# A decoder kernel on one Trainium2 core: two of the eight roundings of attention weights per tile go from VectorE to GpSimd

## The chip, the core and the metric

The kernel runs on one core of one Trainium2 chip, in one launch. The metric is the time of the launch in microseconds (us); the median of three runs of the kernel before is 1367.86 us (1361.7 to 1369.36). A core has a TensorE (PE in the profile) for matrix products, VectorE (DVE), ScalarE (ACT), GpSimd (POOL) and SyncE (SP). Each engine works through its own list of instructions in order; they wait for each other by semaphores.

## The reference, cut to what matters

Two decoder layers work on 8 sequences of 256 rows, 256 wide (2048 rows in all). Each layer has a self attention, a cross attention to a context of 512 rows and a mixture of experts, each added to `x` after a layer norm. The change lies in the cross attention of the second layer, which imitates 8-bit numbers:

```python
q = (x @ Wq + bq).reshape(1, B * N, H, hd)            # H = 16 heads of 16
k, v = kv[:, :, 0], kv[:, :, 1]                       # 512 keys, all sequences see all
q = fq_sym(q * scale, axis=-1); k = fq_sym(k, axis=-1); v = fq_sym(v, axis=2)
attn = softmax(einsum('bhqd,bhkd->bhqk', q, k))
attn = clip(round(attn / s), 0, 255) * s              # s = max(attn over the keys) / 255
out = einsum('bhqk,bhkd->bhqd', attn, v)
x = x + out @ Wp + bp
```

After it come a layer norm, the router of the second mixture of experts and the experts.

## The kernel before, in words

The 2048 rows are 16 tiles `t` of 128 rows, one row on each partition. `class Cross1` treats one tile in 16 units, one per head `h`; a unit's scores are 128 x 512 (rows by keys), one bank of PSUM. A pair `n = 8 t + h // 2` is two heads, and its weights are 128 x 1024. The methods `tensor`, `vector`, `scalar` and `gpsimd` write out each engine's list by hand: each is a loop over slots `i`, one slot for each unit, and a piece of unit `i - k` is issued in slot `i` (software pipelining). In slot `i`:

- PE: the turn of pair `i // 2 - 4` (four 128 x 128 transposes, `pe_turn`, L1768), then the scores of unit `i` (`pe_scores`, L1762), which wait until the exponential of unit `i - 4` has freed one of four banks. The products with the values (L1781) come a little later.
- DVE: the row maximum of unit `i - 1` (`dve_max`, L1855, from PSUM), and in each odd slot the rounding of pair `i // 2 - 2` (`dve_round`, L1860). Between them stand pieces of other work: the query of the next tile (L1836 to L1851), the layer norms (L264 to L280), the choice of experts (L1269 to L1307).
- POOL: the bias of the exponential for unit `i - 1` (`pool_nb`, L1951: one number per row, the maximum times the row's scale, plus log 255). In some slots also the copy of the query (L1946), `x + bp` (L1967), the power of a layer norm (L273), and, in every even slot while there are any, an indirect DMA that scatters rows to the experts (L1511). Eight of these follow each pair of tiles from the second pair on: five from slot h = 6 of an odd tile to h = 14, and three up to h = 4 of the even tile after it.
- ACT: the turned weights copied out of PSUM (`act_turn`, L1922), then the exponential of unit `i - 2` (`act_exp`, L1917), which also sums the row.

One rounding is this, from f32 to bf16, where MAGIC is 12582912.0 (1.5 times 2 to the 23rd, so that adding it rounds to a whole number):

```python
q.e.tensor_scalar(self.ei[n % 2], self.ee[n % 3], MAGIC, MAGIC + 256.0, ALU.add, ALU.subtract)
```

There are three buffers of exponentials (`ee`) and two of rounded weights (`ei`). Earlier in the program, `kv_pool` prepares the keys on POOL during the second self attention; L1664 there is the same kind of instruction as the rounding, an addition and a subtraction of MAGIC, over 128 x 256 f32, and L1667 is a minimum and a maximum over the same shape. `up(name, ...)` counts a semaphore up and `at(name, ...)` gives the count that belongs to an event.

Of the kernel before, what the change touches and what calls it, by code (L numbers as in the profile page):

```python
# [10 lines left out]
ALU = mybir.AluOpType  # L11
# [133 lines left out]
def decoder(nc, I, out):  # L145
    with ExitStack() as ctx:
# [950 lines left out]
        class Experts:  # L1097
# [417 lines left out]
            def gpsimd(self, q):  # L1515
                L, K = self.L, self.K
                steps(self.rows_out, self.K - 1 if L else 0)
                ln_pow(q, self.ln, B - 1)
                steps(self.rows_out, 99)
                steps([self.pool_scatter(q, B - 1)], 99)  # L1520
                if L == 0:
                    q.wait_ge(*self.base())
                    q.e.memset(kM, 0.0).then_inc(*up("kM0"))
                    for t in range(T):
                        q.wait_ge(at("x_c0", t), at("w_xa", "r"), at("xn", 2, t))
                        q.e.tensor_tensor(x[:, t, :], x[:, t, :], b_m0, ALU.add).then_inc(*up("x_b0", t))
                for n in range(self.NT):
                    q.wait_ge(at(self.y_by(n), L, n), at("place", L, n, 1))
                    q.e.indirect_dma_start(YS[L], bass.IndirectOffsetOnAxis(ap=self.dst[n % self.NY], axis=0),  # L1529
                                           self.YB[n % self.NY], None).then_inc(*landing(f"st{n % self.NY}", L, n))  # L1530
# [43 lines left out]
        def kv_tensor(q, ring):  # L1574
            for c in range(4):
                bk, free = banks.take(ring, ("kv", c), [("kv_f", c)])
                q.wait_ge(at("w_cr1", "bp"), at("w_xa", "r"), *free)
                pair_mms(q, PS[bk][:, :], [(ctxT[:, k, 128 * c:128 * c + 128], wkv[:, k, :]) for k in range(2)]).then_inc(*up("kv", c))
                yield
                yield  # L1580
                bk, free = banks.take(ring, ("kv_v", c), [("kv_vT", c)])
                q.wait_ge(at("kv_f", c), *free)
                for m in range(2):
                    mm = q.e.transpose(PS[bk][:, 128 * m:128 * m + 128], kv_f[:, 256 + 128 * m:384 + 128 * m], idf[:, :])
                mm.then_inc(*up("kv_v", c))
                for _ in range(12):
                    yield
                bk, free = banks.take(ring, ("kv_k", c), [("kv_kM", c, 1)])
                q.wait_ge(at("kv_3", c), *free)
                for g in range(8):  # L1590
                    mm = q.e.transpose(PB[bk][:, 128 * g:128 * g + 128], K3[:, 2 * g:2 * g + 2, :].rearrange("p h c -> p (h c)"), idb[:, :])
                mm.then_inc(*up("kv_k", c))
                yield
            for _ in range(6):
                yield
            bk, free = banks.take(ring, ("kv_q",), [("kv_Vq",)])
            q.wait_ge(at("kv_q8"), *free)
            for c in range(4):

                keys = vq[:, :, 256 * (c // 2):256 * (c // 2) + 256].rearrange("p m (n o) -> p m o n", o=2)  # L1600
                for m in range(2):
                    mm = q.e.transpose(PB[bk][:, 256 * c + 128 * m:256 * c + 128 * m + 128], keys[:, m, c % 2, :], idb[:, :])
            mm.then_inc(*up("kv_q"))

        def kv_vector(q):
            e = q.e
            q.wait_ge(*kv_base())
            e.memset(K3, 0.0).then_inc(*q.step())
            for c in range(4):
                q.wait_ge(at("kv", c), at("w_cr1", "bp"), at("kv_v", c - 1), q.chain())  # L1610
                e.tensor_tensor(kv_f, PS[banks.of["kv", c]][:, :], bkv, ALU.add).then_inc(*up("kv_f", c))
                yield
                yield
                q.wait_ge(at("kv_f", c))
                e.tensor_reduce(kv_am, heads(kv_f[:, 0:256], 16), AX, ALU.max, apply_absolute_value=True).then_inc(*q.step())
                yield
                q.wait_ge(q.chain())
                e.tensor_scalar(kv_s, kv_am, 1.0 / 127.0, 1e-8, ALU.mult, ALU.max).then_inc(*q.step())
                yield
                q.wait_ge(q.chain())  # L1620
                e.reciprocal(kv_r, kv_s).then_inc(*up("kv_r", c))
                for _ in range(10):
                    yield
                for o in range(2):
                    q.wait_ge(at("kv_k", c), at("kM0"))
                    e.tensor_copy(kM[64 * o:64 * o + 64, o::2, 128 * c:128 * c + 128],
                                  PB[banks.of["kv_k", c]][64 * o:64 * o + 64, :].rearrange("p (g n) -> p g n", g=8)).then_inc(*up("kv_kM", c, o))
                yield
            q.wait_ge(at("kv_vT", 3))
            e.tensor_reduce(sv[:, 0:2], vT, AX, ALU.max, apply_absolute_value=True).then_inc(*q.step())  # L1630
            yield
            q.wait_ge(q.chain())
            e.tensor_scalar(sv[:, 0:2], sv[:, 0:2], 1.0 / 127.0, 1e-8, ALU.mult, ALU.max).then_inc(*q.step())
            yield
            q.wait_ge(q.chain())
            e.reciprocal(sv[:, 2:4], sv[:, 0:2]).then_inc(*q.step())
            yield
            q.wait_ge(q.chain())
            for m in range(2):
                e.tensor_scalar(vT[:, m, :], vT[:, m, :], sv[:, 2 + m:3 + m], None, ALU.mult).then_inc(*q.step())  # L1640
            yield
            q.wait_ge(q.chain())
            for m in range(2):
                e.tensor_scalar(vT[:, m, :], vT[:, m, :], MAGIC, MAGIC, ALU.add, ALU.subtract).then_inc(*q.step())
            yield
            q.wait_ge(q.chain())
            e.tensor_scalar(vq, vT, 127.0, -127.0, ALU.min, ALU.max).then_inc(*up("kv_q8"))
            yield
            q.wait_ge(at("kv_q"))
            e.tensor_copy(Vq, PB[banks.of[("kv_q",)]].rearrange("p (c n) -> p c n", c=4)).then_inc(*up("kv_Vq"))  # L1650

        def kv_pool(q):
# [4 lines left out]
            for c in range(4):  # L1657
# [21 lines left out]
                e.tensor_copy(K3[:, :, 16:32], k3).then_inc(*q.step())  # L1679
                yield  # L1680
                q.wait_ge(q.chain())
                e.tensor_tensor(K3[:, :, 32:48], k3, K3[:, :, 16:32], ALU.subtract).then_inc(*up("kv_3", c))
                for _ in range(3):
                    yield

# [18 lines left out]
        class Cross1:  # L1704
# [53 lines left out]

            def pe_scores(self, q, t, h):
                bk, free = banks.take(self.r2, ("c1_s", t, h), [("c1_exp", t, h)])  # L1760
                q.wait_ge(at("c1_q3", t), at("kv_kM", 3, 1), at("kM0"), *free)
                q.e.matmul(PS[bk][:, :], self.q3T[t % 2][:, h // 2, :], kM[:, h, :], start=True, stop=True).then_inc(*up("c1_s", t, h))  # L1762

            def pe_turn(self, q, n):
                bk, free = banks.take(self.r3, ("c1_at", n), [("c1_aT", n)])
                q.wait_ge(at("c1_ei", n), *free)
                for c in range(4):
                    mm = q.e.transpose(PS[bk][:, 128 * c:128 * c + 128], self.eiw[n % 2][:, 128 * c:128 * c + 128], idf[:, :])  # L1768
                mm.then_inc(*up("c1_at", n))
# [84 lines left out]
                q.wait_ge(at("c1_s", t, h), at("c1_nb", t - 1, h), *ends(4))  # L1854
                q.e.tensor_reduce(self.mm[:, h:h + 1], PS[banks.of["c1_s", t, h]][:, :], AX, ALU.max, negate=True).then_inc(*up("c1_mx", t, h))  # L1855

            def dve_round(self, q, n):

                q.wait_ge(at("c1_exp", *self.unit(2 * n + 1)), at("c1_at", n - 2))
                q.e.tensor_scalar(self.ei[n % 2], self.ee[n % 3], MAGIC, MAGIC + 256.0, ALU.add, ALU.subtract).then_inc(*up("c1_ei", n))  # L1860

            def dve_on(self, q, t):
                q.wait_ge(at("c1_rs", t), at("c1_pv", 8 * t + 7), at("c1_ot", t - 1))
# [2 lines left out]
            def vector(self, q):  # L1866
# [12 lines left out]
                for i, (t, h) in enumerate(self.rounds):  # L1879
                    if 1 <= i < self.N + 1:  # L1880
                        self.dve_max(q, *self.unit(i - 1))
                    if 5 <= i < self.N + 5 and i % 2:
                        self.dve_round(q, i // 2 - 2)
                    if h == 7 and 2 <= t < T + 2:
                        q.wait_ge(at("c1_o", t - 2), at("c1_xb", t - 2))
                        e.tensor_tensor(x[:, t - 2, :], x[:, t - 2, :], PS[banks.of["c1_o", t - 2]][:, 0:256], ALU.add).then_inc(*up("x_c1", t - 2))
# [26 lines left out]

            def act_exp(self, q, t, h):
                n = H * t + h
                q.wait_ge(at("c1_nb", t, h), at("c1_ei", n // 2 - 3), at("c1_rs", t - 2))
                q.e.activation(self.ee[n // 2 % 3][:, 512 * (h % 2):512 * (h % 2) + 512], PS[banks.of["c1_s", t, h]][:, :], ACT.Exp, bias=self.nb[:, h:h + 1],  # L1917
                               scale=self.sq[t % 2][:, h:h + 1], accum_out=self.se[t % 2][:, h:h + 1]).then_inc(*up("c1_exp", t, h))

# [34 lines left out]
            def gpsimd(self, q):  # L1954
# [3 lines left out]
                for i, (t, h) in enumerate(self.rounds):  # L1958
                    if 1 <= i < self.N + 1:
                        self.pool_nb(q, *self.unit(i - 1))  # L1960
                    if h == 10 and self.ln5(t) is not None:
                        ln_pow(q, 5, self.ln5(t))
                    if h == 10 and t + 1 < T:
# [222 lines left out]
```

## Time and profile before

| what | value |
|---|---|
| median of three runs | 1367.86 us |
| the profiled execution, its own time | 1366.42 us |
| its span, first to last instruction | 1364.3 us |
| granted TensorE clock, mean | 0.916 of full speed |
| second cross attention | from about 781 us to about 1108 us of the span |

The profile is one execution. Its times are from the start of the span; 2.1 us of the execution's time lie outside it. A row of a group of instructions gives its line, engine, operation, what it writes from what it reads, the count, then the busy time and the mean time of one instruction, then how long the engine was idle just before them and what ended the idle time. "TENSOR_SCALAR work<-work 128x1024 bf16<-128x1024 f32" is the rounding.

### The profile page before, as it was taken

The numbers are of one execution on the slowest core, as the hardware profiler recorded it, in microseconds if no ns is written. First come the engines' busy times: TensorE is split into PE (matmuls) and PEld (weight loads), VectorE is DVE, ScalarE is ACT, GpSimd is POOL, SyncE is SP. The second block draws the span as 40 slices with busy tenths as digits, with TensorE's granted clock in tenths as the row PEclk, the third lists the DMA queues.
The fourth block names the chain that finished last, engine by engine and source line by source line (L and its number), as shares of the span: only waits on it lengthen the run. The fifth ranks groups of instructions, "written<-read, shape, count | busy, mean of one in ns | idle before, by whom it ended". The sixth has DMA issues, their size and how long they took to land.

```text
span 1364.3 us, 24773 instructions
## 1 busy us (share of the span) xinstructions
PE 1140.4 (84%) x7640; PEld 809.8 (59%) x7679; DVE 898.8 (66%) x2501; ACT 632.9 (46%) x1432; POOL 577.2 (42%) x886
## 2 busy tenths in 40 slices
PE   3699989994999999668887677877777778999988
PEld 2577767772566666446665345655555554788755
DVE  5576764774432333388877399999999864656657
ACT  3165654331211111225554498988889851433300
POOL 6143542248211111125565354466655653455500
PEclk8799999995999999879898789888889778999989
DMA  5866735013111111265441300000000014455454
GB/s 146 199 202 157 198 106 175 27 48 110 52 47 47 47 42 44 79 176 152 120 127 33 125 4 1 6 29 33 29 18 29 25 40 136 128 161 157 146 180 144
DMA packets 75805, 127.10 MB, mean 93 GB/s; under 512 B 11703, under 2 KB 59063, under 8 KB 72279
## 3 DMA queue, kind: packets, MB, share of 16 engines
q1 hardware_dynamic: 62142, 95.13, 25.3%
q0 software_dynamic: 10272, 28.39, 5.7%
q10 hardware_dynamic: 3264, 2.01, 0.5%
q8 instruction: 65, 1.06, 0.3%
q14 instruction: 62, 0.51, 0.1%
HBM read 76.97 MB, written 48.13 MB: 92 GB/s over the span
## 4 chain that ended last, share of the span: by engine, by line
PE 56%; issue 12%; ACT 9%; POOL 9%; DVE 6%; DMA 5%; SPq 2%; ACTq 1%; POOLq 0%; DVEq 0%
PE ps L228 17%; PE ps L1173 15%; PE ps L1190 7%; ACT work L1917 6%; POOL work L1951 3%; PE ps L482 3%; POOL xs_scratch L1511 2%; PE ps L1182 2%; PE ps L1158 2%; DMA W<-work 2%; PE ps L495 1%; PE ps L464 1%; DVE work L608 1%; DMA W<-q_parts 1%; PE ps L508 1%
## 5 line engine op out<-in xcount | busy, mean ns | idle before, releaser
L1173 PE MATMUL ps<-W,work 128*128 x628 | 227.5, 495 | 1.6 <-issue 1.4
L1917 ACT ACTIVATE work<-ps,work 128x512 f32<-128x512 f32 x256 | 205.1, 821 | 40.4 <-POOL work L1951 39.1
L1529 POOL DMA_INDIRECT ys_scratch<-work x118 | 113.1, 958 | 260.2 <-DVE work L1373 113.4
L1855 DVE TENSOR_REDUCE work<-ps 128x1 f32<-128x512 f32 x256 | 172.7, 681 | 14.3 <-PE ps L1762 8.1
L1423 DVE TENSOR_TENSOR work<-work,ps 128x128 f32<-128x128 f32 (+1 forms) x118 | 49.7, 421 | 199.2 <-ACT work L1492 198.6
L608 DVE TENSOR_REDUCE work<-ps 128x2 f32<-128x512 f32 (+1 forms) x192 | 127.2, 685 | 71.4 <-PE ps L464 70.2
L787 POOL TENSOR_SCALAR_AFFINE_SELECT work<-work 128x256 f32<-128x256 f32 (+1 forms) x192 | 92.6, 485 | 157.5 <-ACT work L721 156.4
L1951 POOL TENSOR_SCALAR work<-work 128x1 f32<-128x1 f32 x256 | 99.8, 390 | 128.3 <-DVE work L1855 113.0
L1173 PEld LDWEIGHTS ps<-W,work 128*128 128x128 f32 x628 | 110.9, 191 | 68.9 <-issue 63.1
L721 ACT ACTIVATE work<-ps 128x512 f32<-128x512 f32 x192 | 110.6, 599 | 66.6 <-PE ps L482 66.0
L1492 ACT ACTIVATE work<-ps 128x128 f32<-128x128 f32 (+1 forms) x118 | 45.3, 384 | 164.7 <-PE ps L1173 164.7
L1190 PE MATMUL ps<-W,work 128*128 x470 | 121.1, 380 | 0.0
L1762 PE MATMUL ps<-SM,work 128*128 128x512 bf16 x217 | 90.9, 421 | 31.9 <-ACT work L1917 28.8
L1768 PE MATMUL ps<-idf,work 128*128 128x128 f32 x512 | 88.1, 300 | 18.8 <-ACT work L1922 16.6
L1860 DVE TENSOR_SCALAR work<-work 128x1024 bf16<-128x1024 f32 x128 | 93.5, 731 | 3.8 <-ACT work L1917 3.3
L482 PE MATMUL ps<-W 104*128 104x256 bf16 (+1 forms) x512 | 76.1, 258 | 21.8 <-DMA W<-work 14.3
L273 POOL TENSOR_TENSOR rstd<-ve,columns 128x2 f32<-128x2 f32 x48 | 36.7, 764 | 129.3 <-DVE ve L269 128.2
L1190 PEld LDWEIGHTS ps<-W,work 128*128 128x128 f32 x470 | 80.2, 190 | 12.1 <-issue 0.3
L1768 PEld LDWEIGHTS ps<-idf,work 128*128 128x128 f32 x512 | 64.8, 155 | 37.9 <-issue 24.0
L1488 ACT COPY work<-ps 128x256 f32<-128x256 f32 x118 | 44.1, 374 | 85.1 <-PE ps L1158 84.6
L464 PE MATMUL ps<-W 126*128 126x128 bf16 x512 | 71.3, 237 | 13.1 <-DMA W<-q_parts 13.0
L1922 ACT COPY work<-ps 128x512 f32<-128x512 f32 x128 | 79.8, 624 | 5.0 <-PE ps L1768 5.0
(261 smaller groups left out, 2398.9 us busy)
## 6 DMA issues: line engine op xcount, KB each, us to landing
work<-xs_scratch SPq DMA_DIRECT2D x79, 132.0 KB, 2.2
W<-ys_scratch SPq DMA_DIRECT2D x16, 512.0 KB, 3.8
q_parts<-work SPq DMA_DIRECT2D x48, 128.0 KB, 1.9
W<-in_w_in SPq DMA_DIRECT2D x6, 1024.0 KB, 11.2
W<-q_parts SPq DMA_DIRECT2D x15, 384.0 KB
work<-xs_scratch SPq DMA_DIRECT2D x39, 130.0 KB, 2.1
W<-k_parts SPq DMA_DIRECT2D x8, 512.0 KB
W<-in_w_out SPq DMA_DIRECT2D x1, 4096.0 KB, 18.9
```

The lines of the kernel that those rows point to most:

```text
L228: mm = q.e.matmul(out_, l, r, start=start and i == 0, stop=i == n - 1, skip_group_check=True)
L482: mm = q.e.matmul(PS[bk][:, w * i:w * i + w], ks[0:NM, h // self.per, 128 * kt:128 * kt + 128], qs[0:NM, h, 256 - w:256], start=i == 0, st ...
L608: q.e.tensor_reduce(self.m[:, j, h0:h0 + n], ov, AX, ALU.max).then_inc(*up("mx", L, b, u))
L721: q.e.activation(self.pt(b, g, kind), PS[banks.of["ps2", L, b, g, kind]][:, :], ACT.Exp, scale=0.25).then_inc(*up("exp", L, b, g, kind))
L1173: mm = q.e.matmul(PS[bks[c]][:, 0:N], self.XT[s % 2][:, k, :], w[:, k, bass.ds(regs[s] + 512 * c if c else regs[s], N)], start=k == 0, sto ...
L1190: mm = q.e.matmul(PS[bk][:, 0:256], self.UT[s % 2][:, 128 * c:128 * c + 128], w[:, bass.ds(regs[s] + 256 * c if c else regs[s], 256)], sta ...
L1529: q.e.indirect_dma_start(YS[L], bass.IndirectOffsetOnAxis(ap=self.dst[n % self.NY], axis=0), self.YB[n % self.NY], None).then_inc(*landing ...
L1768: mm = q.e.transpose(PS[bk][:, 128 * c:128 * c + 128], self.eiw[n % 2][:, 128 * c:128 * c + 128], idf[:, :])
L1855: q.e.tensor_reduce(self.mm[:, h:h + 1], PS[banks.of["c1_s", t, h]][:, :], AX, ALU.max, negate=True).then_inc(*up("c1_mx", t, h))
L1860: q.e.tensor_scalar(self.ei[n % 2], self.ee[n % 3], MAGIC, MAGIC + 256.0, ALU.add, ALU.subtract).then_inc(*up("c1_ei", n))
L1917: q.e.activation(self.ee[n // 2 % 3][:, 512 * (h % 2):512 * (h % 2) + 512], PS[banks.of["c1_s", t, h]][:, :], ACT.Exp, bias=self.nb[:, h:h ...
L1951: q.e.tensor_scalar(self.nb[:, h:h + 1], self.mm[:, h:h + 1], self.sq[t % 2][:, h:h + 1], LN255, ALU.mult, ALU.add).then_inc(*up("c1_nb", ...
```

## The change

In every eight pairs of a tile, those with `n % 4 == 1` are rounded on POOL, the others on DVE as before; that is 2 of 8 in a tile and 32 of 128 in all. `round_by` gives a pair's counter (`c1_eg` for POOL's, `c1_ei` for DVE's), and the waits of the turn and of the exponential go to the counter of the pair that they mean. POOL issues its roundings in the same slots as DVE would have (h = 7 and h = 15), after the bias of that slot. For the new counter a semaphore is given up: `kM0` and `kv_3`, both counted by POOL, become one, `kv_p`.

```diff
-                q.wait_ge(at("c1_ei", n), *free)
+                q.wait_ge(self.rounded(n), *free)
...
-            def dve_round(self, q, n):
-
-                q.wait_ge(at("c1_exp", *self.unit(2 * n + 1)), at("c1_at", n - 2))
-                q.e.tensor_scalar(self.ei[n % 2], self.ee[n % 3], MAGIC, MAGIC + 256.0, ALU.add, ALU.subtract).then_inc(*up("c1_ei", n))
+            def round_by(self, n):
+                return "c1_eg" if n % 4 == 1 else "c1_ei"
+
+            def rounded(self, n):
+                return at(self.round_by(n), n) if n >= 0 else None
+
+            def round(self, q, n, by):
+
+                if self.round_by(n) == by:
+                    q.wait_ge(at("c1_exp", *self.unit(2 * n + 1)), at("c1_at", n - 2))
+                    q.e.tensor_scalar(self.ei[n % 2], self.ee[n % 3], MAGIC, MAGIC + 256.0, ALU.add, ALU.subtract).then_inc(*up(by, n))
...
                     if 5 <= i < self.N + 5 and i % 2:
-                        self.dve_round(q, i // 2 - 2)
+                        self.round(q, i // 2 - 2, "c1_ei")
...
             def act_exp(self, q, t, h):
                 n = H * t + h
-                q.wait_ge(at("c1_nb", t, h), at("c1_ei", n // 2 - 3), at("c1_rs", t - 2))
+                q.wait_ge(at("c1_nb", t, h), self.rounded(n // 2 - 3), at("c1_rs", t - 2))
...
                     if 1 <= i < self.N + 1:
                         self.pool_nb(q, *self.unit(i - 1))
+                    if 5 <= i < self.N + 5 and i % 2:
+                        self.round(q, i // 2 - 2, "c1_eg")
```

The other edits only rename `kM0` to `kv_p, zero` and `kv_3` to `kv_p, k3` where they are counted and waited for.

## Rows read from the trace of the kernel before

**Rows 1.** The page's busy times of all engines over the span.
```profile
PE 1140.4 (84%) x7640; PEld 809.8 (59%) x7679; DVE 898.8 (66%) x2501; ACT 632.9 (46%) x1432; POOL 577.2 (42%) x886
```
**Rows 2.** Busy time by stretch; columns PE, PEld, DVE, ACT, POOL, clock, DMA, GB/s.
```profile
985.00:1005.00 20.00, 15.79 (x146) 11.67 (x148) 19.27 (x49) 18.60 (x46) 10.79 (x22) 0.91 0.06 22
```
**Rows 3.** Groups by line and shape, 790 to 1170 us.
```profile
L1917 ACT ACTIVATE work<-ps,work 128x512 f32<-128x512 f32 x249 | 199.7, 822 | 37.2 <-POOL work L1951 36.0
L1855 DVE TENSOR_REDUCE work<-ps 128x1 f32<-128x512 f32 x248 | 167.2, 681 | 9.3 <-PE ps L1762 6.9 <-remote 1.4 <-issue 0.2
L1951 POOL TENSOR_SCALAR work<-work 128x1 f32<-128x1 f32 x248 | 96.6, 390 | 119.6 <-DVE work L1855 104.3 <-ACT work L1917 5.7
L1860 DVE TENSOR_SCALAR work<-work 128x1024 bf16<-128x1024 f32 x126 | 92.2, 732 | 3.8 <-ACT work L1917 3.3
L1762 PE MATMUL ps<-SM,work 128*128 128x512 bf16 x208 | 86.5, 416 | 29.8 <-ACT work L1917 26.7
```
**Rows 4.** Waits, 790 to 1170 us: total, times, longest.
```profile
POOL work L1951 <- DVE work L1855: 104.3, 134, 1.8
ACT work L1917 <- POOL work L1951: 36.0, 52, 2.1
```
**Rows 5.** POOL's one-input instructions, whole span: ns min/median/max, first and last start.
```profile
L1664 POOL TENSOR_SCALAR W<-W x4: 1069/1158/1171, 631.6 to 723.8; 128x256 f32<-128x256 f32 x4
L1667 POOL TENSOR_SCALAR W<-W x4: 399/399/400, 633.2 to 726.0; 128x256 f32<-128x256 f32 x4
L1946 POOL TENSOR_SCALAR work<-work x16: 816/826/1060, 776.9 to 1080.2; 128x768 bf16<-128x768 f32 x16
L1951 POOL TENSOR_SCALAR work<-work x256: 254/265/883, 781.4 to 1107.1; 128x1 f32<-128x1 f32 x128
```
**Rows 6.** Instructions in order of time (start, us), three pairs on POOL and DVE.
```profile
723.51 1.29 DVE L608 TENSOR_REDUCE work<-ps 128x2 f32<-128x512 f32 x2 [0.20 <-PE ps L464]
723.82 1.07 POOL L1664 TENSOR_SCALAR W<-W 128x256 f32<-128x256 f32 x1
...
975.30 0.82 POOL L1946 TENSOR_SCALAR work<-work 128x768 bf16<-128x768 f32 x1
975.53 1.14 DVE L1860 TENSOR_SCALAR work<-work 128x1024 bf16<-128x1024 f32 x1
...
630.34 1.15 POOL L793 TENSOR_TENSOR work<-aux,work 128x512 bf16<-128x512 f32 x1
630.44 1.09 DVE L618 CAST work<-work 128x32 bf16<-128x32 f32 x1
```
**Rows 7.** Order of time on POOL: biases beside the slots h = 7 and 15.
```profile
970.37 0.65 POOL L1951 TENSOR_SCALAR work<-work 128x1 f32<-128x1 f32 x2
974.24 0.27 POOL L1951 TENSOR_SCALAR work<-work 128x1 f32<-128x1 f32 x1 [1.32 <-DVE work L1855]
983.43 0.61 POOL L1951 TENSOR_SCALAR work<-work 128x1 f32<-128x1 f32 x2
991.68 0.63 POOL L1951 TENSOR_SCALAR work<-work 128x1 f32<-128x1 f32 x1 [0.91 <-DVE work L1855]
1001.86 0.64 POOL L1951 TENSOR_SCALAR work<-work 128x1 f32<-128x1 f32 x1 [0.61 <-DVE work L1855]
```
**Rows 8.** Order of time on DVE: roundings and maxima after those biases.
```profile
972.03 0.77 DVE L1860 TENSOR_SCALAR work<-work 128x1024 bf16<-128x1024 f32 x1
983.91 0.68 DVE L1860 TENSOR_SCALAR work<-work 128x1024 bf16<-128x1024 f32 x1
986.95 0.67 DVE L1855 TENSOR_REDUCE work<-ps 128x1 f32<-128x512 f32 x1
995.00 0.68 DVE L1860 TENSOR_SCALAR work<-work 128x1024 bf16<-128x1024 f32 x1
1003.68 0.69 DVE L1860 TENSOR_SCALAR work<-work 128x1024 bf16<-128x1024 f32 x1
1006.83 0.69 DVE L1855 TENSOR_REDUCE work<-ps 128x1 f32<-128x512 f32 x1
```

More of the change, by code:

```diff
@@ L1522, in gpsimd @@
                     q.wait_ge(*self.base())
-                    q.e.memset(kM, 0.0).then_inc(*up("kM0"))
+                    q.e.memset(kM, 0.0).then_inc(*up("kv_p", "zero"))
                     for t in range(T):
@@ L1588, in kv_tensor @@
                 bk, free = banks.take(ring, ("kv_k", c), [("kv_kM", c, 1)])
-                q.wait_ge(at("kv_3", c), *free)
+                q.wait_ge(at("kv_p", "k3", c), *free)
                 for g in range(8):
@@ L1624, in kv_vector @@
                 for o in range(2):
-                    q.wait_ge(at("kv_k", c), at("kM0"))
+                    q.wait_ge(at("kv_k", c), at("kv_p", "zero"))
                     e.tensor_copy(kM[64 * o:64 * o + 64, o::2, 128 * c:128 * c + 128],
@@ L1681, in kv_pool @@
                 q.wait_ge(q.chain())
-                e.tensor_tensor(K3[:, :, 32:48], k3, K3[:, :, 16:32], ALU.subtract).then_inc(*up("kv_3", c))
+                e.tensor_tensor(K3[:, :, 32:48], k3, K3[:, :, 16:32], ALU.subtract).then_inc(*up("kv_p", "k3", c))
                 for _ in range(3):
@@ L1760, in pe_scores @@
                 bk, free = banks.take(self.r2, ("c1_s", t, h), [("c1_exp", t, h)])
-                q.wait_ge(at("c1_q3", t), at("kv_kM", 3, 1), at("kM0"), *free)
+                q.wait_ge(at("c1_q3", t), at("kv_kM", 3, 1), at("kv_p", "zero"), *free)
                 q.e.matmul(PS[bk][:, :], self.q3T[t % 2][:, h // 2, :], kM[:, h, :], start=True, stop=True).then_inc(*up("c1_s", t, h))
```

## The prediction, made before the changed kernel was timed

> **What bounds the kernel now.** The busy times of the page come first: PE 84% and DVE 66% of the span [rows 1]. They are means over stages, and the change lies in one stage, so the next view is busy time by stretch. In a stretch of the second cross attention DVE is busy 19.27 of 20 us, ACT 18.60, PE 15.79 and POOL 10.79 [rows 2]. The groups of that stage say who is late: DVE's maxima waited 9.3 us in all in some 330 us and its roundings 3.8 us, while ACT's exponentials waited 37.2 us, 36.0 of them for POOL's bias [rows 3]. The waits carry it one step back: POOL's bias waited 104.3 us for DVE's maximum [rows 4]. So DVE sets the pace, the chain being maximum, bias, exponential, and ACT is close behind. POOL looks half idle, but it stands between DVE and ACT, and whatever it does first delays a bias.
>
> **What one rounding costs on DVE.** 0.68 us [rows 8], mean 0.732 with those that were held up [rows 3]; 32 go, at most 32 x 0.68 = 21.8 us.
>
> **What one rounding costs on POOL.** The trace has no 128 x 1024 one there, so I bound it. Lower end: the same shape grows as a minimum and maximum do, 0.399 us at 256 elements and 0.826 at 768 [rows 5], which is 0.83 ns per element, so 1.04 us at 1024. Upper end: L1664 is this very pair of operations (add MAGIC, subtract MAGIC) at 256 elements and takes 1.158 us, 2.9 times L1667 of the same shape; four of them are 4.63 us. Is the 1.158 perhaps a collision with DVE? No: the shortest of the four, 1.07 us, ran while DVE was only in a reduction from PSUM [rows 6]. Is it a fixed surcharge? The bias, also a one-input two-operation instruction with an addition, but of one element, takes 0.254 us at its shortest [rows 5], so whatever is fixed fits in that. The rest, 1.158 - 0.254 = 0.904 us, belongs to 256 elements; four times that and the start are 0.254 + 3.62 = 3.87 us at 1024. I take **3.87 us** (from the shortest L1664, 1.069, it would be 3.5), since that row is the nearest in its operations, and keep 1.04 and 4.63.
>
> The Trainium skill, GPSIMD Engine Reference, "7. Performance pitfalls for Q7 kernels", says that an fp32 chain in which each step needs the last costs 4 cycles per element. An estimate by it is 1024 x 4 / 1.2 GHz = 3.4 us, or 3.7 with the start; by that the sum below would be some 5 us smaller. The same reference, "4.1 Engine selection", calls one-input work on GpSimd roughly line rate; that is my rival A, and the trace speaks against it only by the four rows of L1664.
>
> **What it holds up.** POOL is in order. The rounding stands behind the bias of unit h = 6 (or 14), and behind it are the bias of the next unit, then all later biases, and the scatters, which nobody in the stage waits for. Waits of the rounding itself cost nothing: the exponential it needs belongs to a unit three before the bias just done. There are two gates, both counted from the end E of that bias; the rounding ends at E + 3.87 + 0.1 for the handovers = E + 3.97.
>
> Gate 1, DVE's next rounding. A DVE instruction in its fast two-port form does not run beside a POOL instruction: L1860 at 975.53 took 1.14 us and ended 0.55 us after POOL's L1946 did; a cast of only 32 columns took 1.09 us and ended just behind POOL's L793 [rows 6]. So DVE's rounding in slot h = 9 (or 1) starts no earlier than E + 3.97, and all maxima behind it wait.
>
> Gate 2, the loop through ACT. The next bias (0.27), its exponential (0.82), the scores of the unit four later, which need its bank (0.42) [rows 3, 5], and three handovers of some 0.1, an estimate, put the maximum of the unit four later at no earlier than E + 3.97 + 1.8 = E + 5.77.
>
> **The sum.** Four roundings in two tiles, read at 970 to 1008 us. Each delay is against the start that DVE had before; DVE has nearly no idle time in which to catch up, so a delay stays.
>
> 1. Odd tile, h = 7. The first of two biases at 970.37 ends at 970.70 [rows 7]. Gate 1: 974.67 against 972.03 [rows 8], +2.64. POOL's own queue gives the same: between this bias and that of unit 14 it waited for DVE once, 1.32 us [rows 7], and 3.97 - 1.32 = 2.65.
> 2. Odd tile, h = 15. E = 983.74 [rows 7]. DVE's next rounding stood at 983.91 [rows 8] and is 0.6 us earlier without the one moved, so it gets in first or nearly so. I let gate 2 decide: 989.51 against the maximum at 986.95 [rows 8], +2.56. (Where POOL gets in first, gate 1 makes it 987.71 - 983.91 = +3.80.)
> 3. Even tile, h = 7. The bias at 991.68 took 0.63 us, not 0.27, since DVE's rounding ran before it; that goes, so E = 991.68 + 0.63 - 0.36 = 991.95 [rows 7]. Gate 1: 995.92 against 995.00 [rows 8], +0.92.
> 4. Even tile, h = 15. E = 1001.86 + 0.28 = 1002.14 [rows 7]. Gate 1: 1006.11 against 1003.68 [rows 8], +2.43; gate 2 gives 1007.91 - 1006.83 = +1.08, and the later wins.
>
> Together +8.55 us in two tiles, x 8 = +68.4 us. DVE's relief is inside this: it is spent on arriving early at a gate. The first tiles, in which no scatters run, and the last round are counted like the rest. The semaphore edits cost nothing: the merged counter is counted by one engine in the order of its program, and as many waits are issued as before. PE's turn waits for the rounding too, but exactly as long as the bias behind it. After the stage everything moves back as a whole. Sum: 1366.42 + 68.4 = 1434.8 us against the profiled execution; the median of the runs is 1.4 us above that one, so I say 1435 us.
>
> **The rivals.**
>
> A, rounding at line rate (faster). POOL takes 1.04 us. Then gate 1 opens before DVE comes in items 3 and 4 and, with 1.14 against a gap of 1.32 us, in item 1, so DVE keeps its 0.68; in item 2 gate 2 opens at 983.74 + 1.14 + 1.8 = 986.68, 0.27 before the maximum, worth about 0.2. Total 24 x 0.68 + 8 x 0.2 = 17.9 us, 1366.4 - 17.9 = 1348.5 us. ACT has 37.2 us of waiting to give [rows 3], so it does not cap this. It decides from about 1.8 us per rounding downward. For it: three of four rows of POOL's one-input work. Against it: the only row with these operations. 9%.
>
> B, a fixed surcharge (no change). The excess of L1664 over L1667, 0.76 us, is paid once: 1.04 + 0.76 = 1.80 us. Items 1 and 2 lose 0.6 and 0.5 us, items 3 and 4 gain about 0.7 and 0.3: 1366.4 + 8 x 0.1 = 1367 us. Against it the bias at 0.254. 5%.
>
> C, the port does not hold DVE for the whole rounding (slower, less). Long POOL work and fast DVE work might share. Then only POOL's queue and gate 2 count: 2.65 + 2.56 + 0 + 1.08 = 6.29 in two tiles, +50 us, 1417 us; with a rounding of 3.5 us it is 1405. Against it are the two collisions in rows 6. 18%.
>
> D, the rounding is proportional, 4.63 us (slower, more). 0.76 x 32 = 24 us more: 1459 us, and 1469 where POOL also gets in first in item 2. 18%.
>
> That the change does not do what it says is hard to see here: 32 pairs fall on POOL by a plain rule.
>
> **How the numbers follow.** My forecast (3.5 to 3.9 us per rounding, DVE held at the port) has 50%: 1423 to 1445 us. Of A and B, 14% together, nothing reaches 1395. The range that leaves out these and a tail of D is 1395 to 1465 us. Faster by over 0.5% (below 1361, about what a measurement can tell from no change) is A with a part of B: 10%. Within 0.5%: 4%. Slower: forecast, C and D, 86%.
>
> **What would show it.** In the changed profile: L1866 or so on POOL, 32 times, at 3.5 to 3.9 us each (A: about 1.0, B: 1.8, D: 4.6). 96 roundings left on DVE, with 24 or so of them 2 us and longer, ending just behind POOL's (C: none over 1.3 us). DVE's share in the stage falls from 96% to about 80%, and ACT's waits for POOL's bias grow from 36 us to about 100. The longest single wait is some 3 us, once per POOL rounding. Two tiles take 50 us and not 41.7. I would be wrong if the rounding is below 2 us, or if the exponentials run far enough behind the biases that a bias 4 us late is not missed: ACT is 93% busy, and a reader who trusts that more than the gates would expect the loss to be a few us.

## The result: slower, 1445.3 us

| | us |
|---|---|
| before, median of 4 runs | 1368.6 (1361.7 to 1375.8) |
| changed kernel, median of 4 runs | 1445.3 (1439.1 to 1448.2) |
| ratio, with its 95% interval | 1.055 (1.049 to 1.062) |
| span of the profiled execution, before and after | 1364.3 and 1437.1, +72.8 |

The forecast was 1435 us, range 1395 to 1465. The busy times of the page after, for [rows 1]:

```profile
PE 1170.8 (81%) x7679; PEld 827.6 (58%) x7679; DVE 897.9 (62%) x2469; ACT 634.9 (44%) x1432; POOL 682.1 (47%) x918
```

POOL has 105 us more work, and DVE almost as much as before, 0.9 us less in all, with 32 instructions fewer. (The groups of [rows 3] start at 790 us; the ones below cover the whole stage, so compare means there and not totals.) The groups of the stage in the changed kernel, the waits, and the stage as one stretch (columns as in [rows 2]):

```profile
L1924 ACT ACTIVATE work<-ps,work 128x512 f32<-128x512 f32 x256 | 201.4, 794 | 100.3 <-POOL work L1958 100.1
L1855 DVE TENSOR_REDUCE work<-ps 128x1 f32<-128x512 f32 x256 | 174.3, 683 | 85.2 <-PE ps L1762 84.6 <-issue 0.2
L1762 PE MATMUL ps<-SM,work 128*128 128x512 bf16 x256 | 119.8, 477 | 17.6 <-ACT work L1924 14.6 <-ACT work L1919 1.1
L1867 POOL TENSOR_SCALAR work<-work 128x1024 bf16<-128x1024 f32 x32 | 119.6, 3736 | 2.7
L1867 DVE TENSOR_SCALAR work<-work 128x1024 bf16<-128x1024 f32 x96 | 72.4, 754 | 6.3 <-ACT work L1924 6.3
```
```profile
ACT work L1924 <- POOL work L1958: 100.1, 67, 3.2
PE ps L1768 <- POOL work L1867: 85.2, 32, 5.4
DVE work L1855 <- PE ps L1762: 84.6, 76, 4.5
```
```profile
781.10:1184.00 402.90, 285.96 (x2197) 196.41 (x2196) 309.05 (x683) 290.08 (x686) 292.15 (x378) 0.79 0.05 18
```

The same stretch of the kernel before:

```profile
781.70:1109.50 327.80, 252.69 (x2166) 177.48 (x2202) 310.87 (x716) 287.90 (x687) 187.95 (x346) 0.87 0.07 24
```

A rounding on POOL takes 3.74 us in the mean. The stage is 75.1 us longer (402.9 - 327.8), so the whole loss of the profiled execution (72.8 us) lies in it. ACT does the same work in both, 288 and 290 us; its waits for a bias rose from 39.1 to 100.1 us. DVE's share fell from 95% of the stage to 77%, but its busy time hardly fell, 310.87 to 309.05 us, though 32 roundings are gone from its list. TensorE's granted clock in the stage fell from 0.87 to 0.79 with its busy share (77% to 71%), and the scores took 0.48 us, not 0.42.

One rounding, in an odd tile, slot h = 7, in order of time (POOL, ACT, PE and DVE; some pieces left out):

```profile
1007.67 0.35 POOL L1958 TENSOR_SCALAR work<-work 128x1 f32<-128x1 f32 x1
...
1008.05 0.78 ACT L1924 ACTIVATE work<-ps,work 128x512 f32<-128x512 f32 x1 [0.55 <-POOL work L1958]
1008.11 3.65 POOL L1867 TENSOR_SCALAR work<-work 128x1024 bf16<-128x1024 f32 x1
...
1009.06 0.68 DVE L1867 TENSOR_SCALAR work<-work 128x1024 bf16<-128x1024 f32 x1
...
1011.81 1.12 PE L1768 MATMUL ps<-idf,work 128*128 128x128 f32 x4 [4.33 <-POOL work L1867]
1011.84 0.27 POOL L1958 TENSOR_SCALAR work<-work 128x1 f32<-128x1 f32 x1
1012.14 0.78 ACT L1924 ACTIVATE work<-ps,work 128x512 f32<-128x512 f32 x1 [3.22 <-POOL work L1958]
...
1012.71 1.06 PE L1762 MATMUL ps<-SM,work 128*128 128x512 bf16 x2
1013.39 0.69 DVE L1855 TENSOR_REDUCE work<-ps 128x1 f32<-128x512 f32 x1 [1.41 <-PE ps L1762]
```

The reader is to see three things. The bias behind the rounding comes 3.8 us after the one ahead of it, and ACT stands still for 3.22 us. PE stands 4.33 us in front of the turn. And DVE's own rounding at 1009.06, which began 0.95 us into POOL's, takes its plain 0.68 us: the port did not hold this one.

### The profile page after: what moved, and what is told of

The parts are those of the page before. It is cut to its first block and busy times, and to the rows that moved or that the text cites. A ratio compares the mean times of both kernels' runs of the same rounds, so it can differ in the third digit from the quotient of the medians.

```text
span 1437.1 us, 24587 instructions
## 1 busy us (share of the span) xinstructions
PE 1170.8 (81%) x7679; PEld 827.6 (58%) x7679; DVE 897.9 (62%) x2469; ACT 634.9 (44%) x1432; POOL 682.1 (47%) x918
## 5 line engine op out<-in xcount | busy, mean ns | idle before, releaser
L1924 ACT ACTIVATE work<-ps,work 128x512 f32<-128x512 f32 x256 | 201.4, 794 | 100.3 <-POOL work L1958 100.1
L1768 PE MATMUL ps<-idf,work 128*128 128x128 f32 x512 | 105.6, 343 | 93.2 <-POOL work L1867 85.2
L1768 PEld LDWEIGHTS ps<-idf,work 128*128 128x128 f32 x512 | 74.5, 177 | 124.6 <-POOL work L1867 96.6
L1762 PE MATMUL ps<-SM,work 128*128 128x512 bf16 x256 | 119.8, 477 | 17.6 <-ACT work L1924 14.6
L1958 POOL TENSOR_SCALAR work<-work 128x1 f32<-128x1 f32 x256 | 86.4, 338 | 95.3 <-DVE work L1855 81.4
L1867 POOL TENSOR_SCALAR work<-work 128x1024 bf16<-128x1024 f32 x32 | 119.6, 3736 | 2.7
L1190 PEld LDWEIGHTS ps<-W,work 128*128 128x128 f32 x470 | 80.2, 190 | 12.1 <-issue 0.4
L1929 ACT COPY work<-ps 128x512 f32<-128x512 f32 x128 | 76.1, 594 | 18.8 <-PE ps L1768 18.8
L1488 ACT COPY work<-ps 128x256 f32<-128x256 f32 x118 | 44.1, 373 | 85.0 <-PE ps L1158 85.0
```

The costliest lines, as they stand in the source:

```text
L1190: mm = q.e.matmul(PS[bk][:, 0:256], self.UT[s % 2][:, 128 * c:128 * c + 128], w[:, bass.ds(regs[s] + 256 * c if c else regs[s], 256)], sta ...
L1958: q.e.tensor_scalar(self.nb[:, h:h + 1], self.mm[:, h:h + 1], self.sq[t % 2][:, h:h + 1], LN255, ALU.mult, ALU.add).then_inc(*up("c1_nb", ...
```

## The experiments

All were timed beside the kernel before on the same chip, which stood at 1366.8 to 1370.8 us. "Stage" is the time from the start of the first exponential to that of the last in the profiled execution (326.9 us before, 402.1 after). It is the better measure here: the first exponential starts at anything from 780.4 to 795.3 us in these profiles, though the code ahead of it is the same but for renamed counters and, in two kernels, a memset; so the time of a profiled execution carries up to 15 us that have nothing to do with the change.

**e1_minmax.** Is it the price of these operations?

```diff
+                    if by == "c1_eg":
+                        q.e.tensor_scalar(self.ei[n % 2], self.ee[n % 3], 255.0, 0.0, ALU.min, ALU.max).then_inc(*up(by, n))
```

> The changed kernel, but the 32 instructions on POOL are a minimum and a maximum (255, 0) over the same 128 x 1024, f32 to bf16, in the place of the addition and subtraction of MAGIC; those pairs are left unrounded. Theory, price: the loss comes from what this pair of operations costs on POOL (3.65 us); as minimum and maximum it takes 1.04 us and the kernel comes out at rival A's time, 1348 to 1356 us, faster than before. Rival, place: any instruction of that size between the biases loses, whatever its operations; then 1 us in each of 32 slots still costs, 1375 us or more.

Measured: 1382.0 us, ratio 1.009 (1.005 to 1.013), stage 336.3.

```profile
L1868 POOL TENSOR_SCALAR work<-work 128x1024 bf16<-128x1024 f32 x32 | 36.3, 1133 | 2.7
```

The price is near what rival A had (1.13 us in the mean against 1.04), its time is not: 1382 and not 1348 us. So most of the loss is the price, 66 of 75 us of stage. But a block of 1.1 us between two biases loses too, 9.4 us of stage, and DVE's relief did not pay for it: the rival is right about this kernel's time.

**e2_idle_twin.** The block alone, on the kernel before, on a spare buffer, nobody waiting for it:

```diff
+                    if 5 <= i < self.N + 5 and i % 2 and (i // 2 - 2) % 4 == 1:
+                        q.wait_ge(q.chain(), at("c1_exp", *self.unit(i - 4)))
+                        q.e.tensor_scalar(spare, spare, MAGIC, MAGIC, ALU.add, ALU.subtract).then_inc(*q.step())
```

> The kernel before, all 128 roundings on DVE, and on POOL, in the 32 slots of the change, an addition and subtraction of MAGIC over a spare 128 x 1024 f32 buffer that nobody waits for. Theory, bias: most of the loss is the bias held up in POOL's queue (gate 2 of the prediction); about 50 to 65 us over before, 1418 to 1433 us. Rival, turn: most of the loss is PE's turn that waits for the late rounding, with the scores queued behind it; without that wait the kernel is within 15 us of before, under 1385 us.

Measured: 1462.0 us, ratio 1.068 (1.066 to 1.071), stage 415.5, more than the change itself. A block that nobody waits for suffices for all of the loss, so the turn's wait is not needed. The theory's size was too low (its 50 to 65 us came out as 95). What the run does not do is set the bias apart from the port: the block holds DVE too, whose busy time in the stage is 333.0 us against 310.9 in the kernel before, for the same instructions. That DVE keeps its 32 roundings here may be why the stage is 13 us longer than the changed kernel's; no run shows it.

**e3_scores_first.** The other wait taken off the scores:

```diff
+                    late = self.round_by(i // 2 - 4) == "c1_eg"
-                    if 8 <= i < self.N + 8 and i % 2 == 0:
+                    if 8 <= i < self.N + 8 and i % 2 == 0 and not late:
                         self.pe_turn(q, i // 2 - 4)
                     if i < self.N:
                         self.pe_scores(q, t, h)
+                    if 8 <= i < self.N + 8 and i % 2 == 0 and late:
+                        self.pe_turn(q, i // 2 - 4)
```

> The changed kernel, but in the 32 slots in which PE turns a pair rounded by POOL, the scores of the slot are issued before the turn, so that no scores are queued behind the wait for POOL. Theory, two gates: the turn's wait (85 us in the changed kernel's trace) and the late bias lie beside each other for all but about 1 us each time; 1415 to 1435 us. Rival, bias alone: the turn's wait is hidden behind the bias's, no change, 1440 to 1448 us. Rival, turn: 1375 to 1400 us.

Measured: 1449.0 us, ratio 1.061 (1.057 to 1.064), stage 406.3. No gain, so the turn costs nothing in the changed kernel, as the rival "bias alone" had it. (Bias and port stay together in this run too.)

**e4_prices.** POOL's instructions by themselves, 36 at the end of its list.

> The kernel before with 36 instructions added at the end of POOL's list, three of each kind, each after the one before is done, with little else running. Theory, slope by operation: add-subtract costs some 3.5 ns per element in f32 and bf16 alike (3.65 us at 1024, 1.9 at 512, 1.07 at 256), minimum-maximum 1.04 us at 1024; a single addition is as cheap as that, about 1.0. Rival: the price is of the two-operation form with an addition in it, and one addition alone costs half of it, 1.9 us. The kernel's time says nothing here.

One of each kind at 1024 columns, and add-subtract at 512 and 256. The line number is that of a helper. The operations are, from the top: add and subtract into bf16, the same into f32, at 512 and at 256 columns, minimum and maximum, multiply and add, add and add, multiply and multiply, one addition (L2040), one multiplication (L2041):

```profile
1301.84 3.63 POOL L2030 TENSOR_SCALAR W<-W 128x1024 bf16<-128x1024 f32 x1
1309.27 3.63 POOL L2030 TENSOR_SCALAR W<-W 128x1024 f32<-128x1024 f32 x1
1322.56 1.92 POOL L2030 TENSOR_SCALAR W<-W 128x512 f32<-128x512 f32 x1
1326.57 1.07 POOL L2030 TENSOR_SCALAR W<-W 128x256 f32<-128x256 f32 x1
1331.15 1.09 POOL L2030 TENSOR_SCALAR W<-W 128x1024 f32<-128x1024 f32 x1
1334.67 1.09 POOL L2030 TENSOR_SCALAR W<-W 128x1024 f32<-128x1024 f32 x1
1337.03 3.69 POOL L2030 TENSOR_SCALAR W<-W 128x1024 f32<-128x1024 f32 x1
1349.64 1.09 POOL L2030 TENSOR_SCALAR W<-W 128x1024 f32<-128x1024 f32 x1
1354.90 2.77 POOL L2040 TENSOR_SCALAR W<-W 128x1024 f32<-128x1024 f32 x1
1363.47 2.77 POOL L2041 TENSOR_SCALAR W<-W 128x1024 f32<-128x1024 f32 x1
```

The slope for add-subtract is right: (3.63 - 1.07) / 768 = 3.33 ns per element. The guess at a single addition is not, 2.77 us, and the rival's 1.9 is not either. The surprise is that multiply-and-add costs what minimum-and-maximum costs, 1.09 us. A rounding can be written with two of them: times 1, plus MAGIC.

**e5_relief_only.** What is DVE's relief worth by itself?

```diff
                 if n >= 0 and self.round_by(n) == "c1_eg":
+                    return at("c1_exp", *self.unit(2 * n + 1))
...
-                if self.round_by(n) == by:
+                if self.round_by(n) == by == "c1_ei":
```

> The changed kernel without the 32 instructions on POOL: those pairs are rounded by nobody, PE turns what lies in the buffer, and waits for the pair's exponential only. Nothing else is moved. Theory, DVE bound: DVE sets the pace, 32 x 0.6 us come back, 1346 to 1350 us (stage 307 us, against 327 before). Rival, loop: with DVE relieved the loop bias, exponential, scores, maximum and ACT's own work bind nearly at once; 0 to 8 us come back, 1360 to 1368 us. e1_minmax, which was slower than before in spite of the relief, speaks for the rival.

Measured: 1363.7 us, ratio 0.995 (0.993 to 0.998), stage 319.3. The rival "loop" has it: a fourth of DVE's roundings taken away for nothing brings 7.6 us of stage. That is the most that a move of these 32 could bring. (This kernel and e1 leave 32 pairs unrounded; they are experiments only.)

**e6_two_halves.** Two blocks of 512 columns, the second behind the next bias.

```diff
+                    for lag in (0, 1):
+                        j = i - lag
...
+                            part = slice(512 * lag, 512 * lag + 512)
+                            q.e.tensor_scalar(self.ei[n % 2][:, part], self.ee[n % 3][:, part], MAGIC, MAGIC + 256.0, ALU.add, ALU.subtract)
```

> The changed kernel, each POOL rounding in two halves of 512 columns (1.92 us each by e4_prices), the second one behind the next bias. The sum of POOL's work is 0.2 us larger per pair. Theory, longest block: what counts is how long a bias can be held up past its slack of about 1 us, so two blocks of 2 us cost less than one of 3.7: 1400 to 1425 us. Rival, sum: nothing is caught up between two slots that follow each other, 1440 to 1450 us.

Measured: 1463.5 us, ratio 1.069 (1.067 to 1.072), stage 418.3: worse than either theory. The waits tell why:

```profile
ACT work L1929 <- PE ps L1768: 85.7, 53, 2.4
ACT work L1924 <- POOL work L1958: 44.1, 56, 1.8
```

ACT hardly waits more for biases (44 us; 39 before) but for the turned weights (86 us; 5 before), which now come later still. It copies them in its own order, ahead of an exponential.

**e7_multiply_add and e8_multiply_add_spread.** The rounding from two cheap instructions, in one slot (e7) or with the second one slot later, behind the next bias (e8):

```diff
+                                q.e.tensor_scalar(self.ee[n % 3], self.ee[n % 3], 1.0, MAGIC, ALU.mult, ALU.add).then_inc(*q.step())
...
+                                q.wait_ge(q.chain(), at("c1_at", n - 2))
+                                q.e.tensor_scalar(self.ei[n % 2], self.ee[n % 3], 1.0, -(MAGIC + 256.0), ALU.mult, ALU.add).then_inc(*up("c1_eg", n))
```

> The changed kernel, each POOL rounding as two instructions of the cheap kind: times 1, plus MAGIC in place, then times 1, plus -(MAGIC + 256) into bf16; both in the slot of the change. The result is the same to the bit. By e4_prices 1.09 us each, 2.3 us for both with the wait between them, not 3.65. Theory, price: between e1_minmax (1.13 us, stage 337 us) and the changed kernel (3.74 us, stage 402 us) on a line, stage 364 us, 1400 to 1412 us. Rival: a loss per slot, not by length; then as e1_minmax, 1375 to 1388 us.

> As e7_multiply_add, but the second of the two instructions stands one slot later, behind the next bias. Theory, longest block: blocks of 1.1 us mostly fit the slack, as in e1_minmax, 1378 to 1392 us. Rival, sum: as e7_multiply_add, 1400 us or more. Nobody expects it to be faster than before.

Measured: e7 1401.3 us, ratio 1.024 (1.019 to 1.028), stage 360.3, on the line by price. e8 1404.5 us, ratio 1.027 (1.024 to 1.030), stage 363.9: spreading does not help here either.

**e9_spread_scores_first, e11_one_slot_earlier, e12_one_pair_in_eight.** e9 is e8 with the edit of e3. e11 is e9 with POOL's two instructions one slot earlier (`for part, j in ((0, i + 1), (1, i))`). e12 is e11 with `n % 16 == 1`.

> e8_multiply_add_spread (two cheap instructions of 1.1 us in two slots, a bias between them) with the edit of e3_scores_first: in those slots of PE the scores come before the turn that waits for POOL. Theory, two gates: spreading freed the bias (ACT's waits for it 38 us, against 64 in e7) but put the turn later (PE's wait for POOL 74 us, against 54), so only both edits together free the stage; 1375 to 1390 us, stage about 340 us. Rival, POOL's total time: what counts is how much work POOL is given; 1400 to 1408 us, as e7 and e8.

> e9_spread_scores_first with both POOL instructions one slot earlier, the first one behind the bias of unit 2n + 3; it then has to wait for the exponential of unit 2n + 1. Theory, two gates: the turn no longer waits, a bias is still up to 1.2 us late twice; 1372 to 1385 us. Rival: the new wait in POOL's list holds the biases and eats what the turn gains, no better than e9.

> e11_one_slot_earlier with 8 pairs of 128 on POOL, not 32: those with n % 16 == 1, one in each even tile, where POOL has no scatters. Everything that was learned put together. With e5_relief_only the relief of all 32 was worth 6 us, so that of 8 is at most 1.5 us, and each still holds up a bias: 1364 to 1372 us, no difference from before that can be measured. Rival: the POOL work in a quiet tile is free, then 1 us faster, which can't be told from it either; a loss over 5 us would say that the biases bind in the quiet tiles too.

Measured:

- e9: 1406.6 us, ratio 1.024 (1.019 to 1.028), stage 360.9. Easing both gates in this way was not the answer.
- e11: 1389.6 us, ratio 1.012 (1.009 to 1.016), stage 346.1, 15 us of stage better than e9. ACT's wait for turned weights went from 39 to 8 us, while that for biases rose from 38 to 52. It is dearer than expected.
- e12: 1371.1 us, ratio 1.001 (0.999 to 1.003), stage 328.8, no difference.

No version that rounds all pairs beat the kernel before.

**e10_port.** How long does POOL hold DVE?

> The changed kernel with a probe at the end: POOL runs one instruction of 128 x 1024 while DVE runs 40 small ones of 32 columns one after the other, casts (which a POOL instruction held up in the trace of before) in rounds 0, 2 and 4, additions of two SBUF operands in rounds 1, 3 and 5. POOL: rounds 0 and 1 add-subtract, 2 and 3 minimum-maximum, 4 and 5 an addition of two tensors. Theory from the changed kernel's trace: add-subtract holds DVE in its first 1.1 us and, for casts, in its last 0.6, not between; minimum-maximum holds it throughout. Rival, the prediction's gate 1: held from start to end, 3.65 us. The kernel's time says nothing here.

DVE came too late to the first round, which says nothing. The fences show two small instructions of DVE in one row ("x2", the second one held) and POOL's instruction beside them: add-subtract against an addition of two SBUF operands, minimum-maximum against a cast, and an addition of tensors against a cast:

```profile
1451.44 1.14 DVE L2021 TENSOR_TENSOR W<-W 128x32 f32<-128x32 f32 x2 [0.26 <-POOL W L2054]
1456.71 1.12 DVE L2019 CAST W<-W 128x32 bf16<-128x32 f32 x2 [0.26 <-POOL W L2054]
1466.61 1.98 DVE L2019 CAST W<-W 128x32 bf16<-128x32 f32 x2 [0.26 <-POOL W L2054]
```
```profile
1451.50 3.63 POOL L2047 TENSOR_SCALAR W<-W 128x1024 bf16<-128x1024 f32 x1
...
1456.77 1.04 POOL L2049 TENSOR_SCALAR W<-W 128x1024 bf16<-128x1024 f32 x1
...
1466.66 1.89 POOL L2051 TENSOR_TENSOR W<-W 128x1024 f32<-128x1024 f32 x1
```

The other two hold DVE to their end. Against add-subtract the held addition has ended 1.08 us into its 3.63, and none of those that follow beside it is held. Casts against add-subtract were not measured here; the changed kernel's own trace shows that side, below.

## Why the prediction was right, and where it was not

**The price (3.87 us): right.** Measured 3.74 in the mean, 3.65 in the median. It came from the one row with the same two operations [rows 5], and e4 shows that the other rows, on which rival A rested, would have misled by a factor of 3.3 (3.63 against 1.09 us). B and D are out. The Trainium skill, GPSIMD Engine Reference, "4.1 Engine selection" (one input, roughly line rate), holds for some pairs of operations here (1.09 us) and not for this one (3.63). The estimate by "7. Performance pitfalls for Q7 kernels" of the same reference, 4 cycles per element, was 3.4 us without the start; the slope of 3.33 ns measured here agrees, being 4.0 cycles at its 1.2 GHz.

**Gate 1 (DVE's next rounding is held to the end of POOL's): wrong as it was stated, but the port was not idle.** The predicted 24 holds of 2 us and more are not there; the mean of DVE's roundings rose from 0.732 to 0.754 us [rows 3]. The longest are 1.43 and 1.19 us. Two of DVE's roundings, and the POOL one that the first fell into (that of the second, at 1037.88, stands under "The four items"):

```profile
971.04 1.43 DVE L1867 TENSOR_SCALAR work<-work 128x1024 bf16<-128x1024 f32 x1
...
1040.97 1.19 DVE L1867 TENSOR_SCALAR work<-work 128x1024 bf16<-128x1024 f32 x1
```
```profile
970.88 3.65 POOL L1867 TENSOR_SCALAR work<-work 128x1024 bf16<-128x1024 f32 x1
```

The first began 0.16 us into POOL's and ended 1.59 in, so by its plain 0.68 us it ran from about 0.91 us in. The second began 3.09 in and ended 0.55 behind POOL's end. Others, such as the one at 1009.06 above (0.95 in), were free. The collisions in [rows 6] were with instructions of the kind that hold to the end. So of the roundings rival C had the right picture, and its time of 1417 us was too low.

What the prediction, the rival included, did not look at are DVE's small instructions for the choice of experts. Each pair of tiles has them, from the third pair on, beside a rounding on POOL. Four lines of them met it; two of these, in the kernel before and then in the changed one:

```profile
L1278 DVE TENSOR_TENSOR work<-work,ctxN 128x32 f32<-128x32 f32 x6 | 1.1, 192 | 0.2
L1303 DVE TENSOR_SCALAR work<-work 128x8 int32<-128x8 f32 x6 | 1.0, 164 | 0.0
```
```profile
L1278 DVE TENSOR_TENSOR work<-work,ctxN 128x32 f32<-128x32 f32 x6 | 5.4, 908 | 0.2
L1303 DVE TENSOR_SCALAR work<-work 128x8 int32<-128x8 f32 x6 | 4.2, 700 | 0.0
```

With L1296 (two SBUF operands, like L1278) and L1304 (one, like L1303) they are 24 instructions, and all fell into a rounding on POOL: L1278 and L1296 near its start (0.17 to 0.51 us in), L1303 and L1304 near its end (2.96 us in and later), where they stood until it was done. DVE's time in these 24 rose from 3.7 to 14.8 us.

**Gate 2 (the late bias): right as mechanism, but its share is argued and not measured.** The late bias stands in the trace (3.22 us of waiting in the stretch above), ACT's waits for biases rose by 61 us, and e2 and e3 rule out the turn. But every run with a block on POOL has both the late bias and the port; none sets them apart.

What I had wrong is the engine. I reckoned in DVE's time, "DVE sets the pace", with ACT close behind. The four stretches of the sum, in the kernel before, between the ends of the biases of [rows 7] (columns as in [rows 2]):

```profile
970.70:983.74 13.04, 9.03 (x72) 6.22 (x73) 12.83 (x30) 9.58 (x22) 10.10 (x16) 0.74 0.12 43
983.74:992.31 8.57, 7.34 (x73) 5.91 (x73) 8.39 (x23) 8.57 (x23) 5.74 (x11) 1.00 0.18 64
992.31:1002.50 10.19, 7.23 (x64) 4.83 (x62) 9.65 (x23) 8.79 (x21) 5.10 (x11) 0.83 0.01 2
1002.50:1012.33 9.83, 8.49 (x75) 5.61 (x77) 9.83 (x26) 9.55 (x25) 4.61 (x9) 1.00 0.01 3
```

DVE is busy 12.83 of 13.04 us in item 1, ACT all of the 8.57 in item 2, and both nearly all of item 4. In the changed kernel it is POOL in item 1, with four scatters and the rounding:

```profile
1008.11:1023.84 15.73, 10.48 (x76) 7.14 (x77) 12.02 (x28) 9.46 (x22) 13.69 (x17) 0.67 0.10 35
```

So no one engine sets the pace over the stage, and an engine's relief is worth little: e5 takes 18 us off DVE's busy time in it (310.9 to 292.7) and gains 7.6. The waits of ACT for biases and for turned weights, us, from 776 to 1210 us of each trace:

| kernel | stage | bias + turned | growth of stage | growth of waits |
|---|---|---|---|---|
| before | 326.9 | 39.1 + 5.0 | | |
| e5 relief only | 319.3 | 31.7 + 4.7 | -7.6 | -7.7 |
| e12 | 328.8 | 41.1 + 4.7 | +1.9 | +1.7 |
| e1 | 336.3 | 46.5 + 6.0 | +9.4 | +8.4 |
| e11 | 346.1 | 51.5 + 7.6 | +19.2 | +15.0 |
| e7 | 360.3 | 63.9 + 12.1 | +33.4 | +31.9 |
| e9 | 360.9 | 38.2 + 38.8 | +34.0 | +32.9 |
| e8 | 363.9 | 37.5 + 43.0 | +37.0 | +36.4 |
| changed | 402.1 | 100.1 + 18.8 | +75.2 | +74.8 |
| e3 | 406.3 | 98.9 + 23.3 | +79.4 | +78.1 |
| e2 | 415.5 | 113.6 + 14.0 | +88.6 | +83.5 |
| e6 | 418.3 | 44.1 + 85.7 | +91.4 | +85.7 |

That the last two columns agree is arithmetic and proves nothing of the cause: ACT's busy time in the stage is 287 to 292 us in all twelve kernels, so its waits must grow as the stage does. What the table shows is where the added waits lie: behind a bias or behind the turned weights, and both ways pass through POOL, the bias itself and the rounding that the turned weights come from. Where a kernel eased one, the wait came up at the other (e6, e8; e11 the other way round).

**The four items.** The four distances between POOL's roundings in tiles 9 to 11, from their starts (the first is the one at 1008.11 above), and what they were in the kernel before by the ends of the biases ahead of them [rows 7]. The row at 1012.00 is of the kernel before and holds two biases; as with 970.37 and 983.43, the end of the first counts:

```profile
1012.00 0.65 POOL L1951 TENSOR_SCALAR work<-work 128x1 f32<-128x1 f32 x2
```
```profile
1023.84 4.12 POOL L1867 TENSOR_SCALAR work<-work 128x1024 bf16<-128x1024 f32 x1
...
1037.88 3.73 POOL L1867 TENSOR_SCALAR work<-work 128x1024 bf16<-128x1024 f32 x1
...
1050.17 3.63 POOL L1867 TENSOR_SCALAR work<-work 128x1024 bf16<-128x1024 f32 x1
...
1061.95 3.65 POOL L1867 TENSOR_SCALAR work<-work 128x1024 bf16<-128x1024 f32 x1
```

| item | before | after | grew | predicted |
|---|---|---|---|---|
| 1, odd tile, h = 7 | 13.04 | 15.73 | 2.69 | 2.64 |
| 2, odd tile, h = 15 | 8.57 | 14.04 | 5.47 | 2.56 (or 3.80) |
| 3, even tile, h = 7 | 10.19 | 12.29 | 2.10 | 0.92 |
| 4, even tile, h = 15 | 9.83 | 11.78 | 1.95 | 2.43 |

That is 12.2 us here against 8.55. The term that was mis-sized most is item 2. Its rounding takes 4.12 us and not 3.65, since DVE's own rounding had begun 0.06 us ahead of it:

```profile
1023.78 0.68 DVE L1867 TENSOR_SCALAR work<-work 128x1024 bf16<-128x1024 f32 x1
```

That is 0.47 of the missing 2.9 us. ACT waited 3.2 us for biases and 2.5 for turned weights in this stretch, and TensorE's granted clock in it was 0.64 where it had been 1.00; how the rest divides stays open. (POOL's three scatters stood in this stretch before, too.) Items 3 and 4, which I had from gate 1, come out near in part by chance. The port did hold DVE there, but not in one hold of 2 us and more at the next rounding: in item 3 for 0.72 us at L1278 and 0.51 at the rounding at 1040.97, in item 4 for 0.73 us at L1296 and about 0.5 at L1303.

**The total: near by luck.** The sum counted all eight pairs of tiles at 8.55 us. From the first exponential of every second tile they grew by 5.6, 5.7, 11.4, 11.6, 10.1, 12.3, 10.9 and 7.8 us, together 75.2. The first two, in which no scatters run and no experts are chosen, grew by much less than was counted, the five after them by more, and the errors nearly cancel: 68.4 against 75.2. Two tiles take 52.6 to 53.9 us in those five, not 50.

**The relief (0): right.** The prediction said that it is "spent on arriving early at a gate". The busy times in the stage (columns as in [rows 2]) show how much of it went at the port:

```profile
789.80:1109.10 319.30, 248.92 (x2161) 172.50 (x2197) 292.70 (x683) 287.01 (x684) 183.51 (x345) 0.91 0.06 23
```
```profile
787.40:1133.50 346.10, 265.86 (x2189) 178.60 (x2188) 309.37 (x683) 290.98 (x684) 246.39 (x408) 0.86 0.06 22
```
```profile
793.30:1208.80 415.50, 289.83 (x2207) 198.50 (x2205) 332.99 (x715) 289.33 (x685) 301.09 (x376) 0.77 0.05 18
```

With 32 roundings fewer DVE is busy for 292.7 us where nothing runs on POOL in their place, but for 309.1 in the changed kernel and 309.4 in e11, nearly the 310.9 of the kernel before. So at the port DVE lost again most of the 18 us that the 32 roundings had freed. The first fence is e5, the second e11, the third e2, in which nothing was freed and the port shows by itself.

**Slips in the rivals' sums.** A and B forget in places that a relieved DVE comes 0.68 us earlier to gate 1. In B, item 4 by the rule of the sum is a loss of 0.36 us (1004.04 against 1003.68) and not a gain of 0.3, which makes B 1372 us and not 1367. In A, gate 1 opens at 1003.28 in item 4, behind DVE's 1003.00, and at 971.84 in item 1, behind 971.35; A would be some 1355 us and not 1348.5. C with 3.5 us is 1408 and not 1405, since item 3 adds nothing there. None of this moves the forecast or the range.

**The turn (0): right for the change** (e3), wrong as a rule (e6). **PE's clock**, which I had left out, fell; I can't tell its share, since the slower transposes and scores lie in the same loop.

**Still open.** How the loss divides between the late bias and the port, as said. And why e11 lost 19 us of stage, with two blocks of 1.1 us and the turn in time. The wait for the exponential in POOL's list, which its rival named, is not it: POOL stood still for 2.7 us in all before those 32 instructions. What its trace shows instead is DVE's busy time above, 309.4 us and not 292.7, and 12 us more of ACT's waiting for biases.

## What to carry to other kernels

An engine with half its time free may still be the one that may not be late: before giving it work, ask which small instruction in its queue somebody waits for, and set the longest block ahead of that against the slack of the engine that waits. Ask too which of the other engine's instructions the block will hold at a shared port, the small ones included. Read the bound from an experiment, not from the highest busy share: here 18 us taken off an engine that was busy for 95% of the stage gained 8. And a wait that grows with the stage, on an engine whose work is the same, is no proof that this engine sets the pace. A price is to be taken from a row with the same operations, not just the same shape.

## What the runs showed of the hardware that was not expected

- On POOL, one-input instructions of 128 x 1024 f32 cost 1.04 to 1.10 us as minimum-maximum, multiply-add and multiply-multiply, 3.63 us as add-subtract, 3.69 us as add-add, and 2.77 us as a single addition or multiplication (e4). Two multiply-adds (2.2 us) do the rounding of one add-subtract (3.63 us) in e7, where they took 1.14 and 1.16 us in the mean.
- In the changed kernel POOL's add-subtract of 1024 columns held DVE's roundings and other one-input instructions, and ones with two SBUF operands, in about its first 0.9 us. It held one-input ones again in its last 0.7 us (L1303, from 2.96 us in to the end), and neither kind between: roundings that began 0.95 to 1.9 us in took their plain 0.68 us, and the additions of e10 were not held there either. Minimum-maximum (1.04 us) and the addition of two tensors (1.89 us) held both kinds throughout (e10). The Trainium skill, SBUF — State Buffer, "Who interferes with whom", has the other fully blocked for the whole instruction; for these two the trace agrees, for add-subtract the measurement differs.
- It works the other way as well: where a rounding of DVE had begun 0.06 to 0.09 us ahead of it, POOL's took 4.11 to 4.13 us and not 3.65.
